# Query and key projections as three products of rounded parts

## The diff under test

The weights of q and k are split once, in the opening, into a rounded part (a copy on ScalarE) and the rest (a subtraction on VectorE). For each pair ScalarE writes the normalised input in rounded form, two activations of 128x256, and VectorE subtracts it from the exact form, which it still writes for v. q and k are each the sum of three rounded products. For q the two that need only the rounded input come first for both halves, and the two with its rest come behind a wait. The parts of the input lie in the second window buffer of the convolutions, so ScalarE waits for that buffer's clearing earlier than before. Four small buffers of the frequency block (with what lies in them) and the transposed heads move into buffers that other stages use.

```diff
-ACT_SLOTS = {..., "red": 19}
+ACT_SLOTS = {..., "red": 19, "xn": 20}
-DVE_SLOTS = {..., "xn": 19, "taps0": 20, "taps1": 21, "taps2": 22}
+DVE_SLOTS = {..., "xn": 19, "xn_low": 21, "taps0": 20, "taps1": 21, "taps2": 22}
...
-        ab_sq = sb("ab_sq", [P, 2, P])
+        ab_sq = att0
-        logit1 = sb("logit1", [P, P])
+        logit1, att1 = [xh_t[:, k, :] for k in range(CH)]
-        att1 = sb("att1", [P, P])
-        att1_n = sb("att1_n", [P, P])
-        post_att = sb("post_att", [P, C])
+        att1_n, post_att = [xr[:, k * P:(k + 1) * P] for k in range(CH)]
+        wqk_hi = sb("wqk_hi", [P, 2 * QUADS * P], F32R)
+        wqk = cst[:, AT["wq"][0]:AT["wk"][1]]
+        wqk_lo = sb("wqk_lo", [P, 2 * QUADS * P], F32R)
-        h_t = sb("h_t", [P, CH, C])
+        h_t = xh_t
+        xn_hi, xn_lo = [win_1[:, part, :, 0, 1:H + 1, :].rearrange("p a h t -> p a (h t)") for part in range(2)]
...
 # ScalarE
+                if what == "xn":
+                    act.wait_ge(xn_done, 5 * i + 3)
+                    for m in range(2):
+                        act.activation(xn_hi[:, CH * m:CH * m + CH, :], x2[:, m, :].rearrange("p (k x) -> p k x", k=CH), ACT.Identity, bias=gb[:, m:m + 1],
+                                       scale=ga[:, m:m + 1]).then_inc(xn_high, 1)
...
+                        act.wait_ge(cst2_loaded, 16)
+                        act.activation(wqk_hi[:, :], wqk, ACT.Copy).then_inc(wqk_high, 1)
+            act.wait_ge(pool_set, 7)
             for s in range(SLOTS):
                 for what, i in parts(ACT_SLOTS, s, 1, 0):
                     stage(what, i)
-            act.wait_ge(pool_set, 7)
...
 # VectorE
+                if what == "xn_low":
+                    dve.wait_ge(xn_done, 5 * i + 5)
+                    dve.wait_ge(xn_high, 2 * i + 2)
+                    dve.tensor_tensor(xn_lo, xn[:, :, :].rearrange("p m (k x) -> p (m k) x", k=CH), xn_hi.bitcast(F32),
+                                      ALU.subtract).then_inc(xn_low, 1)
...
+                    if what == "x1":
+                        dve.wait_ge(wqk_high, 1)
+                        dve.tensor_tensor(wqk_lo[:, :], wqk, wqk_hi[:, :].bitcast(F32), ALU.subtract).then_inc(wqk_low, 1)
...
 # TensorE, project()
-                xn_all = xn[:, :, :].rearrange("p m x -> p (m x)")
+                x_hi, x_lo = xn_hi, xn_lo
                 if what == "q":
-                    pe.wait_ge(xn_done, 5 * i + 5)
+                    if isinstance(i, int) and i == 0:
+                        pe.wait_ge(wqk_low, 1)
+                    pe.wait_ge(xn_high, 2 * i + 2)
...
                 if what in "qk":
+                    w_at = "qk".index(what) * QUADS * P
+                    dst = [bank[b][:, :] for b in (FRONT if what == "q" else ST_BANK)]
                     for q in quads:
                         if what == "k":
                             after(pe, st_exp, 2 * HEADS * i - QUADS + 1 + q)
-                        dst = bank[(FRONT if what == "q" else ST_BANK)[q]][:, :]
-                        mm(dst, c("w" + what)[:, q * P:(q + 1) * P], xn_all, start=True, stop=True).then_inc(qk_done, 1)
+                        cols = slice(w_at + q * P, w_at + (q + 1) * P)
+                        mm(dst[q], wqk_hi[:, cols], x_hi, start=True, stop=False)
+                        mm(dst[q], wqk_lo[:, cols], x_hi, start=False, stop=False)
+                        if what == "k":
+                            mm(dst[q], wqk_hi[:, cols], x_lo, start=False, stop=True).then_inc(qk_done, 1)
+                    if what == "q":
+                        pe.wait_ge(xn_low, i + 1)
+                        for q in quads:
+                            mm(dst[q], wqk_hi[:, q * P:(q + 1) * P], x_lo, start=False, stop=True).then_inc(qk_done, 1)
```

More of the change, by code:

```diff
@@ L67 @@
 ACT_SLOTS = {"xr": 0, "hid1": 3, "z1": 4, "sum_x": 5, "att0": 6, "att0t": 7, "ab": 7, "o0": 11, "even": 11, "att1": 11,
-             "hid0": 13, "filt": 13, "z0": 14, "red": 19}
+             "hid0": 13, "filt": 13, "z0": 14, "red": 19, "xn": 20}
 DVE_SLOTS = {"n2m": 1, "xh": 3, "xht": 5, "e_min": 5, "att0_inv": 7, "logit1": 9, "att1_n": 12, "gate": 12, "post_att": 14,
-             "se": 16, "x2": 16, "x1": 17, "gvar": 17, "xn": 19, "taps0": 20, "taps1": 21, "taps2": 22}
+             "se": 16, "x2": 16, "x1": 17, "gvar": 17, "xn": 19, "xn_low": 21, "taps0": 20, "taps1": 21, "taps2": 22}
 POOL_SLOTS = {"rn": 1, "squares": 8, "diff0": 12, "grstd": 18}
@@ L334, in program @@
         k_rows = sem("k_rows")
+        wqk_high, wqk_low, xn_high, xn_low = sem("wqk_high"), sem("wqk_low"), sem("xn_high"), sem("xn_low")
         s_done, s_max, maxt_done, maxt_copied = sem("s_done"), sem("s_max"), sem("maxt_done"), sem("maxt_copied")
```

## What the kernel has to compute

```python
qkv = einsum('oc,bct->bot', w_qkv, group_norm(xf, gamma, beta)) + b_qkv
qkv = qkv.reshape(b * 8, 48, T)
q, k, v = qkv[:, :16], qkv[:, 16:32], qkv[:, 32:]
scale = 1 / sqrt(sqrt(16))
w = softmax(einsum('bct,bcs->bts', q * scale, k * scale), axis=-1)
h = einsum('bts,bcs->bct', w, v).reshape(b, c, T)
x = xf + einsum('oc,bct->bot', w_proj, h) + b_proj
```

## Baseline

| | |
|---|---|
| median of 3 runs | 499.68 us |
| profiled execution, its time | 500.01 us |
| its span | 498.2 us |
| TensorE busy | 465.4 us (93%) |
| VectorE busy | 344.7 us (69%) |
| ScalarE busy | 249.3 us (50%) |
| GpSimd busy | 126.4 us (25%) |
| chain that ended last, TensorE's share | 71% |
| chain that ended last, VectorE's share | 13% |
| q and k projections (L1345), share of that chain | 5% |

### Profiler output for the unedited kernel

How to read it: one execution, slowest core, us unless ns; L and a number is a source line. 1 busy time by engine, 2 the same in 40 slices (tenths; PEclk the granted TensorE clock), 3 DMA queues, 4 the chain that set the end, 5 groups by cost and what they waited for, 6 DMA issues and landing times.

```text
span 498.2 us, 10552 instructions
## 1 busy us (share of the span) xinstructions
PE 465.4 (93%) x3790; PEld 374.0 (75%) x3790; DVE 344.7 (69%) x890; ACT 249.3 (50%) x590; POOL 126.4 (25%) x154
## 2 busy tenths in 40 slices
PE   7999999988998999899899989999996999998896
PEld 6877765767586778677776867777774789898895
DVE  1448578867687787788777876876476442776895
ACT  3424756645555555555556455534633431294551
POOL 6022443474012112201120121120110011332762
PEclk9999999898899999999999999999997999998998
DMA  7100012030001001000100000000000000005112
GB/s 271 45 22 2 1 49 91 1 91 23 0 6 44 18 0 42 21 0 0 42 21 0 12 9 0 2 23 1 0 1 22 1 22 2 1 1 168 44 50 77
DMA packets 10639, 15.28 MB, mean 31 GB/s; under 512 B 624, under 2 KB 8944, under 8 KB 10480
## 3 DMA queue, kind: packets, MB, share of 16 engines
q1 hardware_dynamic: 10608, 14.86, 9.3%
HBM read 10.66 MB, written 4.19 MB: 30 GB/s over the span
## 4 chain that ended last, share of the span: by engine, by line
PE 71%; DVE 13%; ACT 6%; issue 4%; POOL 3%; DMA 1%; DVEq 0%; SPq 0%; ACTq 0%; POOLq 0%
PE bank L1232 10%; PE bank L1233 8%; PE bank L1234 8%; PE bank L1345 5%; PE bank L1437 5%; PE bank L1374 5%; PE bank L1411 3%; PE bank L1239 3%; PE bank L1409 2%; PE bank L1465 2%; PE bank L1452 2%; PE bank L1249 2%; DVE nmax L1007 1%; PE bank L1261 1%; PE bank L1297 1%
## 5 line engine op out<-in xcount | busy, mean ns | idle before, releaser
L1232 PE MATMUL bank<-win,w_hi 128*128 128x256 f32 x384 | 117.2, 305 | 2.6 <-POOL win L592 1.2
L1233 PE MATMUL bank<-win,w_hi 128*128 128x256 f32 x384 | 108.9, 284 | 0.0
L1234 PE MATMUL bank<-win,w_lo 128*128 128x256 f32 x384 | 108.7, 283 | 0.0
L751 ACT ACTIVATE prob<-bank 128x512 f32<-128x512 f32 x128 | 69.5, 596 | 69.7 <-PE bank L1409 69.0
L1007 DVE TENSOR_REDUCE nmax<-bank 128x2 f32<-128x512 f32 x128 | 84.9, 687 | 18.8 <-PE bank L1374 18.4
L1232 PEld LDWEIGHTS bank<-win,w_hi 128*128 128x128 f32 x384 | 73.1, 190 | 9.5 <-issue 1.6
L1233 PEld LDWEIGHTS bank<-win,w_hi 128*128 128x128 f32 x384 | 73.3, 191 | 0.4
L1234 PEld LDWEIGHTS bank<-win,w_lo 128*128 128x128 f32 x384 | 73.1, 190 | 0.0
L540 POOL TENSOR_TENSOR first<-first 128x256 f32<-128x256 f32 x24 | 17.7, 737 | 152.7 <-ACT first L643 152.7
L1239 PE MATMUL bank<-ones_r 128*128 128x256 f32 x276 | 50.0, 319 | 1.1 <-DVE ones_r L856 1.1
L1374 PE MATMUL bank<-qk 32*128 32x256 f32 x256 | 33.0, 335 | 12.7 <-DVE nmax L1007 7.2
(11 more groups left out here) (240 smaller groups left out, 900.0 us busy)
## 6 DMA issues: line engine op xcount, KB each, us to landing
w_stage<-convs SPq DMA_DIRECT2D x4, 576.0 KB, 4.0
x_t<-x_px SPq DMA_DIRECT2D x8, 256.0 KB, 3.1
x_in<-x SPq DMA_DIRECT2D x8, 256.0 KB, 2.8
out<-x_pair SPq DMA_DIRECT2D x8, 256.0 KB, 2.2
q<-out SPq DMA_DIRECT2D x1, 2048.0 KB, 8.4
out<-v SPq DMA_DIRECT2D x8, 256.0 KB, 2.1
cst<-small SPq DMA_DIRECT2D x1, 1712.0 KB, 9.1
cst<-small SPq DMA_DIRECT2D x1, 253.5 KB, 3.5
```

The lines of the kernel that those rows point to most:

```text
L751: act.activation(prob[:, x // 4 % 2, x % 4, :, :], bank[ST_BANK[x % 2]][:, :], ACT.Exp, scale=L2_SCALE).then_inc(st_exp, 1)
L1232: mm(dst, hi, x_hi, start=(row == 0), stop=False)
L1233: mm(dst, hi, x_lo, start=False, stop=False)
L1234: return mm(dst, lo, x_hi, start=False, stop=(row == KH - 1))
```

## Forecast, written ahead of the run

The prediction took TensorE's order of work to bound the steady pairs: -4.1 for six pairs, +0.7 pair 1, +0.3 pair 0, +0.2 splitting gave -2.9, from 499.7 to 496.8 us. It predicted 496.7 us, 494.5 to 499.0 with 8 chances in 10.

## On the chip

About level: a run takes 0.43% less time than it did.

The changed kernel takes 497.59 us (median of 20 runs, 493.28 to 499.29) beside 499.47 us for the kernel before (20 runs): by the ratio of all runs 0.9957 of its time, 95% interval 0.9937 to 0.9976, or 1.2 to 3.1 us less. The profiled execution took 498.88 us, with a span of 497.1 us. Single executions of either kernel lie up to 6 us apart, so the two profiled spans, 498.2 and 497.1 us, are no measure of the change; steps between the same places in the traces are.

A forecast was written before the change was run, and what follows sets the result against it.

The forecast's parts named there:

- a gain of more than 0.5%: Whole kernel: faster by over 0.5%, given a chance of 0.57.
- a case that had 0.36: Whole kernel: time within 0.5% of the kernel before, chance 0.36; slower had 0.07.
- The price of a product: TensorE, pairs 2 to 7: a projection falls from 0.86 to 0.69 us, 0.68 us gained per pair, 4.1 in all.
- the added passes cost the steady pairs nothing: Steady pairs: ScalarE's rounding and VectorE's subtraction come several slots ahead of the projection, so TensorE should not wait.
- The way to the other side: All eight pairs: VectorE's 0.70 us more ends last and no products' gain arrives; 5.6 us added, 505.3 us.
- a loss of 0.3 us: Pair 0: the subtraction queues behind the first three depthwise taps and the last q products wait, 0.3 us lost.
- up to 0.7 us: Pair 1: the subtraction stands in VectorE's queue with the low parts of q, costing up to 0.7 us, without gain.
- The splitting of the weights: Opening: one pass each on ScalarE and VectorE, 0.2 us where it doesn't fit into idle time.
- The sum: Whole kernel: -4.1 + 0.7 + 0.3 + 0.2 = -2.9 us, from 499.7 to 496.8 us.

The follow-up runs named there:

- the seven traces: One trace each of the changed kernel and its four variants, two of the kernel before; the changed kernel's median is 497.59 us, the kernel before's 499.47 us.
- the second trace of the kernel before: The kernel before the change, run unaltered once more for another trace: 498.95 us in one execution, steady pairs 45.61 us apart.

## Looking back

### Why the prediction was right, and which of its terms were off

**The outcome.** The change made the kernel about 0.4% faster (497.59 us against 499.47, by the ratio 0.9957) because TensorE's own order of work paces six of the eight pairs, and three rounded products are shorter there than one exact one. With everything else of the change kept and only the old products put back, the kernel took 499.53 us, 1.0004 of the time before, and the steady pairs went back from 44.97 to 45.61 us. The forecast was 496.7 us, within 494.5 to 499.0. It gave the larger chance, 0.57, to a gain of more than 0.5%; the gain measured is smaller than that, a case that had 0.36.

**The price of a product held.** The prediction took an exact projection at 0.86 us and a rounded product of 512 columns, estimated from one of 256, at 0.23. The chain shows 0.23 for each. Four projections save 0.64 to 0.65 us a pair where 0.68 was forecast, six pairs 3.9 where 4.1 was. The Trainium skill, "FP8 and Floating Point Precision", section "TensorE Precision Notes", says that an exact float32 product is four passes through the array, one for each pairing of high and low parts. The times fit that, though no row shows the passes: an exact projection shows as two instructions of 0.43 us, and with a fourth rounded product, low part by low part, the steady pair took 45.87 us, longer than the 45.60 with exact products. So there is a gain only where that fourth product is left out. The Trainium skill, "TensorE: Matmul & The Clock Gate", section "Back-to-back issue gap", gives about 216 ns for an isolated product of 512 columns at the full clock. By the trace it is 0.23 us, at a granted clock of 1.00 from 140 to 280 us. In the same section the Trainium skill gives 131 ns for a sustained stream of them, and this trace doesn't show that: six in a row advanced by 0.23 us each.

**That the added passes cost the steady pairs nothing held.** Each pair gets two roundings on ScalarE and a subtraction of 0.68 us on VectorE. With those passes and the old products, the period was 45.61 us, as before the change. A fourth product of 0.23 us in each of the four projections lengthened the pair by 0.90 us or more, so nothing else was near to setting the pace. The prediction put the passes several slots ahead of their use, and that was too generous:

```profile
267.92 0.68 DVE L994 TENSOR_TENSOR win<-xn,win 128x512 fp32r<-128x512 f32 x1
```

In this steady pair the subtraction ends at 268.60 us and the products that need it begin at 270.17, 1.6 us later, less than one slot (an estimate: 45 us over 24 slots is 1.9). It was enough, as TensorE waited for the subtraction only in pairs 0 and 1. The way to the other side, VectorE adding 0.70 us in all eight pairs, did not come about.

**The opening was mis-sized, in both directions.** The prediction gave pair 0 a loss of 0.3 us, for TensorE's wait for the subtraction; it lost 0.69 (21.36 us against 20.67 from its first float32 transform to its v). What it missed is what the wait does next. Before, ScalarE rounded the first half of q while the second was projected. Now both halves end together, ScalarE rounds them in a row, and the rounding of k, for which the scores wait, comes later. VectorE's queue of taps, subtraction and low parts is just as long: with the subtraction put ahead of the taps, TensorE's wait went and pair 0 still took 21.53 us.

For pair 1 the prediction allowed up to 0.7 us and had the subtraction stand behind VectorE's low parts of q. It stands ahead of them, among the taps; first the kernel before, then the changed one:

```profile
80.78 4.26 DVE L903 SCALAR_TENSOR_TENSOR even<-red,cst,even 128x256 f32<-128x256 f32 x8
...
84.96 1.40 DVE L987 SCALAR_TENSOR_TENSOR qk<-bank,cst,qk 128x512 fp32r<-128x512 f32 x2
```

```profile
82.77 1.00 DVE L913 SCALAR_TENSOR_TENSOR even<-red,cst,even 128x256 f32<-128x256 f32 x2
...
83.69 0.69 DVE L994 TENSOR_TENSOR win<-xn,win 128x512 fp32r<-128x512 f32 x1
...
84.29 3.15 DVE L913 SCALAR_TENSOR_TENSOR even<-red,cst,even 128x256 f32<-128x256 f32 x6
...
87.36 1.40 DVE L1002 SCALAR_TENSOR_TENSOR qk<-bank,cst,qk 128x512 fp32r<-128x512 f32 x2
```

From the first of these taps to the low parts of q it is 4.18 us before and 4.59 after, 0.4 us more, and 4.59 too with the passes kept and the old products put back. So pair 1 pays for the pass, and the shorter products give it nothing. The distance from pair 0's products for v to pair 1's first row maximum grew by only 0.3 us (43.80 against 43.5), because the chain between them also runs through the transfer of the convolutions' weights, which took 3.67 us in this trace and 3.76 in the first one before; over the seven traces it took 3.64 to 3.88.

The splitting of the weights was put at 0.2 us; it fits into idle time, and the opening's steps around it lie 0.06 us further apart.

**The sum.** By the distances: -3.9 + 0.7 + 0.4 + 0.06 = -2.7 us, beside -2.9 forecast. That they lie so near is in part luck: pair 0 cost 0.4 more than forecast, pair 1 0.3 less, the splitting 0.14 less, and the products gained 0.2 less. The medians of 20 runs give -1.9; the interval of the ratio, -1.2 to -3.1, holds the sum. With pairs 0 and 1 left as before, the kernel took 495.71 us, 0.9932 of the time before (0.9907 to 0.9958): the gain of six pairs without the losses of two, 3.9 us by the distances, 3.4 by the ratio.

**What stays open.** The medians show about 0.8 us less than the distances sum to, and TensorE's granted clock bears on that. Averaged over the span it was 0.979 in the changed kernel's 20 executions and 0.982 in 21 of the kernel before, taken with the experiments and not beside those 20; within either kernel the executions at a lower clock are on the whole the longer ones. At 0.977 to 0.981 the kernel before took 500.3 us on average (7 executions) and the changed one 497.5 (9); at 0.983 and 0.984 they took 498.5 (9) and 495.9 (5). So at like clock the gain is 2.6 to 2.8 us, about what the distances give. Whether the change itself lowers the clock a little, or the two averages differ by chance, is not shown.

### What to carry to other kernels

Price a swap of exact for split products by passes: three rounded products took 0.69 us where one exact product took 0.86, a gain that arrives only where TensorE's order sets the end and the splitting lies in other engines' idle time. The same form lost about 1 us in the two pairs that start without convolutions beside them, so a change to a loop is worth testing on its steady rounds and its opening apart. Look, too, at when each sum ends and not only at when the last does: two that end together leave the engine behind them idle first and then with both in a row.

### What the runs showed that was not expected

The pace of TensorE differs between executions of one kernel, with the same instructions and nearly the same starts. After the filler products and an idle 0.9 to 1.1 us of waiting for the constants, the first eight products took 1.14 us in one trace of the kernel before and 2.06 us in the other, close to twice, as at the level of 1.2 instead of 2.4 GHz. That it was the clock is read from these durations alone: the clock column stands at 1.00 from 5 to 10 us in both traces. In the changed kernel's trace, which has the slower start, the next large products begin at 10.56 us instead of 9.21, 1.35 us later. Later the column shows a lower clock too: from 95 to 140 us it stands at 0.91 in the first trace of the kernel before. The same stretch for the changed kernel, and then for the second trace of the kernel before (length, busy us of TensorE, its weight loads, VectorE, ScalarE, GpSimd, granted clock, DMA share and GB/s):

```profile
95.00:140.00 45.00, 42.10 (x333) 32.72 (x333) 32.83 (x78) 27.87 (x64) 17.52 (x18) 0.89 0.11 32
```

```profile
95.00:140.00 45.00, 41.56 (x343) 30.96 (x343) 33.91 (x82) 26.42 (x62) 17.09 (x18) 0.96 0.12 32
```

At 0.89 a convolution's product advanced the chain by 0.21 us near 125 us, where it takes 0.12 in the steady pairs. From 122 to 130 us the column stands at 0.57 there; just ahead, the chain runs through VectorE from 118.10 to 122.29 us, and TensorE waits 1.35 us for its end. From the first row maximum of pair 1 to the products of the input at its end, the changed kernel took 57.07 us; the kernel before took 57.72 in its first trace and 55.50 in its second, with the longer projection in between. So 2 us in one trace against another say nothing of a change here: the distances between fixed places in the steady pairs, the same to 0.1 us in every trace with the same products, are what can be compared.
